# First attention: a new order of work on all engines, and exponentials divided by GpSimd for one head and by ScalarE for the other

**Profile.** The page is one execution under the profiler, slowest core; times in us unless marked ns, Lnnn a source line. Parts: engine busy times, 40 slices in busy tenths (PEclk is TensorE's granted clock), DMA queues, the critical chain, the costliest instruction groups (busy, mean ns, idle before and its releaser), DMA issues. The chain is left out here.

```text
span 2175.2 us, 26848 instructions
## 1 busy us (share of the span) xinstructions
PE 1548.9 (71%) x8265; PEld 970.1 (45%) x8265; DVE 1268.4 (58%) x2921; ACT 888.2 (41%) x1838; POOL 836.3 (38%) x564
## 2 busy tenths in 40 slices
PE   3777877787787887778768758969552755767766
PEld 2444543454445545445444435556242531222356
DVE  4654654555454565445545457436767248999844
ACT  3444444444453454344444326223210216554324
POOL 1353534444443343434443410100000521999725
PEclk9788987988997898898888878759665877898958
DMA  1000000000000000000000000000033121322022
GB/s 49 5 6 1 5 5 0 5 5 5 0 6 6 1 6 5 4 1 5 5 0 0 1 11 6 1 8 17 8 108 88 37 60 39 102 102 87 30 76 80
DMA packets 42464, 53.45 MB, mean 25 GB/s; under 512 B 8529, under 2 KB 29930, under 8 KB 42130
## 3 DMA queue, kind: packets, MB, share of 16 engines
q1 hardware_dynamic: 39634, 46.84, 7.0%
q0 software_dynamic: 2752, 5.65, 1.1%
HBM read 42.82 MB, written 9.26 MB: 24 GB/s over the span
## 5 line engine op out<-in xcount | busy, mean ns | idle before, releaser
L372 POOL TENSOR_TENSOR l0a_A<-l0a_A,l0a_share 128x256 f32<-128x256 f32 (+7 forms) x128 | 269.5, 2106 | 441.0 <-DVE l0a_share L932 441.0
L682 PE MATMUL l0a_tr<-main_ident,l0a_A 128*128 128x128 f32 x1152 | 206.9, 321 | 171.8 <-ACT l0a_FT L519 67.1
L485 ACT ACTIVATE l0a_A<-l0a_ring,l0a_low 128x512 f32<-128x512 f32 (+3 forms) x384 | 217.6, 577 | 269.8 <-DVE l0a_low L924 257.8
L682 PEld LDWEIGHTS l0a_tr<-main_ident,l0a_A 128*128 128x128 f32 x1152 | 156.3, 166 | 238.7 <-issue 163.0
L921 DVE TENSOR_REDUCE l0a_low_part<-l0a_ring 128x2 f32<-128x1024 f32 (+3 forms) x128 | 130.5, 1021 | 172.5 <-PE l0a_ring L665 138.4
L937 DVE COPY l0a_E<-l0a_tr 128x512 f32<-128x512 f32 (+1 forms) x160 | 101.2, 633 | 202.7 <-PE l0a_tr L682 202.7
L691 PE MATMUL l0a_agg<-l0a_E,l0a_F 128*64 128x512 f32 (+3 forms) x768 | 153.0, 538 | 26.5 <-ACT l0a_U L506 26.5
L2860 PE MATMUL mx_ysum<-mx_hst,main_ident 128*128 128x512 f32 x256 | 132.9, 653 | 41.3 <-POOL mx_hst L2979 33.6
L2994 POOL TENSOR_TENSOR mx_dBu<-mx_XI,mx_BB 128x1024 f32<-128x1024 f32 x64 | 139.5, 2207 | 50.0 <-DVE mx_DT L3034 50.0
L691 PE MATMUL l0a_agg<-l0a_E,l0a_VH 128*64 128x512 f32 (+3 forms) x768 | 154.4, 559 | 0.0
L491 ACT ACTIVATE l0a_E<-l0a_tr 128x512 f32<-128x512 f32 (+1 forms) x160 | 89.3, 558 | 159.5 <-PE l0a_tr L682 159.5
(11 more groups left out here) (507 smaller groups left out, 3579.0 us busy)
## 6 DMA issues: line engine op xcount, KB each, us to landing
mx_BB<-mx_brows SPq DMA_DIRECT2D x32, 512.0 KB, 3.5
l0a_wp<-in_wqkv SPq DMA_DIRECT2D x16, 192.0 KB
moe_rows<-moe_XR SPq DMA_DIRECT2D x2, 1032.0 KB
moe_Wg<-in_f_wg SPq DMA_DIRECT2D x8, 256.0 KB, 6.0
moe_Wu<-in_f_wu SPq DMA_DIRECT2D x8, 256.0 KB, 6.1
moe_Wd<-in_f_wd SPq DMA_DIRECT2D x8, 256.0 KB, 6.2
moe_Y<-rt_zeros SPq DMA_DIRECT2D x2, 1024.0 KB, 11.1
e_back<-moe_Y SPq DMA_DIRECT2D x8, 256.0 KB, 4.9
```

The source lines that it names most:

```text
L372: pool.tensor_tensor(a, a, spread(share[:, it, :], [P, 2, w]), ALU.mult).then_inc(shared, 1)
L485: act.activation(A[:, it % 3, h, c0:c0 + n], pair(k % 2)[:, h, 0:n], ACT.Exp, bias=low[:, it, h:h + 1], accum_out=sums[:, h:h + 1]).then_i ...
L682: mm = pe.transpose(tr[n % 2][:, at:at + P], A[:, it % 3, h, t * P:(t + 1) * P], ident[:, :])
```

**Timings so far.**

| | before |
|---|---|
| time, median of 3 runs (lowest to highest) | 2180.07 us (2178.55 to 2181.68) |
| the profiled execution: time, span | 2177.02 us, 2175.2 us |
| granted TensorE clock, mean over the span; from 100 to 1200 us | 0.824; 0.86 |
| busy from 100 to 1200 us: PE, DVE, ACT, POOL | 849.6, 577.8, 504.2, 468.5 us |
| all divisions on POOL (L372), 128 of them | 269.5 us, mean 2106 ns |
| all copies of E by ACT (L491), 160 of them | 89.3 us, mean 558 ns |

**Computes.**

```python
attn = jax.nn.softmax(sim.astype(jnp.float32), axis=-1)
out = jnp.einsum('bhij,bhjd->bhid', attn, v)
adj = jnp.clip(attn.reshape(b * HEADS, n, n) + jnp.eye(n), 0.0, 1.0)
deg = jnp.sum(adj, axis=-1, keepdims=True)
feats = v.reshape(b * HEADS, n, DHEAD)
for l in range(2):
    h = feats @ gnn_w[l] + gnn_b[l]
    h = jnp.einsum('bij,bjd->bid', adj, h) / deg
    feats = jax.nn.gelu(h + feats, approximate=False)
out = out + (feats @ lin_w + lin_b).reshape(b, HEADS, n, DHEAD)
out = out.transpose(0, 2, 1, 3).reshape(b, n, HEADS * DHEAD)
return layer_norm(out @ Wo, gamma_out)
```

**Change tried.** Every engine's list in the first attention gets a new order, in `body` and in `scores`. `shares` on GpSimd divides head 0 only; a new `shares` on ScalarE divides head 1, by a copy with a scale for each row. Transposes wait for both. The transposes of tile 6 and 7 (groups 12 to 19) move into the next body; the transposes and copies of FT (`turn_f`, `keep_ft`) move ahead of the scores, and `mix` and `keep_gl` to their start. The row maxima and the sums of a tile's two pieces lie side by side and are combined with a reduction instead of an operation on two tensors.

```diff
@@ GpSimd
             def shares(u, it):
                 pool.wait_ge(share_done, u * ST + (it + 1))
                 w = (it + 1) * P
-                a = A[:, it % 3, :, 0:w]
-                pool.tensor_tensor(a, a, spread(share[:, it, :], [P, 2, w]), ALU.mult).then_inc(shared, 1)
+                a = A[:, it % 3, 0, 0:w]
+                pool.tensor_tensor(a, a, share[:, it, 0:1].broadcast_to([P, w]), ALU.mult).then_inc(shared, 1)
...
@@ ScalarE
+            def shares(u, *tiles):
+                for it in tiles:
+                    act.wait_ge(share_done, u * ST + (it + 1))
+                    a = A[:, it % 3, 1, 0:(it + 1) * P]
+                    act.activation(a, a, ACT.Copy, scale=share[:, it, 1:2]).then_inc(shared_act, 1)
...
                     exps(u, 0)
                     exps(u, 1)
-                    turn_out(u, 0)
+                if second:
+                    keep_u2(g, 0)
+                if more:
+                    shares(u, 0, 1)
                     exps(u, 2)
                     exps(u, 3)
-                if second:
-                    keep_u2(g, 0)
-                if more:
-                    turn_out(u, 2)
+                if third:
+                    keep_gl(g, 0)
+                if more:
+                    shares(u, 2)
+                    turn_out(u, 0)
+                    shares(u, 3)
                     exps(u, 4)
                     exps(u, 5)
+                if third:
+                    keep_gl(g, 1)
+                if more:
+                    turn_out(u, 2)
+                    shares(u, 4)
+                    exps(u, 6)
+                    exps(u, 7)
                     turn_out(u, 4)
...
                 if more:
                     keep_v(u, 0)
+                if third:
+                    keep_ft(g, 0)
+                    keep_ft(g, 1)
+                if more:
                     keep_v(u, 1)
                 gelu1(g, 1)
                 scores(u if more else None, g, prev)
@@ TensorE, scores
                 if more:
-                    score(u, 2)
-                    turn(u, 0)
-                    score(u, 3)
-                    turn(u, 1)
-                if two:
-                    second(g, 1, 0, 1, 2)
-                if more:
-                    score(u, 4, 5)
-                    turn(u, 2, 3)
...
-                if three:
-                    for c in range(2):
-                        turn_f(g, c, u * NK + 3 if more else g * NK + NK)
...
+                    score(u, 2, 3)
                 if three:
                     pe.wait_ge(s1a_done, g * 2 + 2)
                     mix(g, 0)
                 if more:
+                    turn(u, 0, 1, prev=prev)
+                if two:
+                    second(g, 1, 0)
+                if more:
+                    score(u, 4, 5)
                 if three:
                     mix(g, 1)
                 if more:
+                    turn(u, 2, 3)
                 if two:
+                    second(g, 1, 1, 2, 3)
+                if more:
+                    score(u, 6)
...
                 if more:
+                    score(u, 8, 9)
+                    turn(u, 6, 7, 8)
                 if two:
                     product2(g, prev, 1)
                 if more:
-                    turn(u, 12, 13, 14, 15)
+                    score(u, 10, 11)
+                    turn(u, 9, 10, 11)
@@ TensorE, body
                 attend(g, 0)
                 if more:
+                    pe.wait_ge(exp_done, g * NEXP + (NEXP - 2))
...
+                    project(u, ring[0], 0, nb, q_ready)
                     pe.wait_ge(comp_hi, u + 1)
                     pe.wait_ge(comp_lo, u + 1)
-                turn(g, 16, 17)
...
+                turn(g, 12, 13)
                 if more:
                     pe.wait_ge(exp_done, (g + 1) * NEXP)
                     project(u, ring[1], 1, nb, k_ready)
+                turn(g, 14, 15)
                 product1(g, 0)
+                turn(g, 16, 17, 18, 19)
                 attend(g, 1)
                 if more:
                     values(u, nb, 0)
                 product1(g, 1)
+                if third:
+                    turn_f(g, 0)
+                    turn_f(g, 1)
                 if more:
                     values(u, nb, 1)
@@ VectorE
-                        dve.tensor_reduce(low_part[:, r, it - 4, :], src, AX_X, ALU.max, negate=True).then_inc(low_part_done, 1)
+                        dve.tensor_reduce(low_part[:, it - 4, :, r], src, AX_X, ALU.max, negate=True).then_inc(low_part_done, 1)
                         if r:
                             dve.wait_ge(low_part_done, u * ST + 2 * (it - 3))
-                            dve.tensor_tensor(low[:, it, :], low_part[:, 0, it - 4, :], low_part[:, 1, it - 4, :],
-                                              ALU.min).then_inc(low_done, 1)
+                            dve.tensor_reduce(low[:, it, :], low_part[:, it - 4, :, :], AX_X, ALU.min).then_inc(low_done, 1)
...
                 if more:
                     composite_lo(u)
+                turn_out(g, 13)
+                if more:
+                    keep_q_lo(u)
+                turn_out(g, 15)
+                if more:
+                    keep_k_lo(u)
+                turn_out(g, 17)
+                turn_out(g, 19)
                 own_share(g, 0)
                 own_factors(g, 0)
-                turn_out(g, 17)
...
                 out1(g, 0)
```

More of the change, by code:

```diff
@@ L222, in l0_attention @@
         low = sb("low", [P, ST, 2])
-        low_part = sb("low_part", [P, 2, ST // 2, 2])
+        low_part = sb("low_part", [P, ST // 2, 2, 2])
         total = sb("total", [P, ST, 2])
-        total_b = sb("total_b", [P, ST // 2, 2])
+        total_part = sb("total_part", [P, ST // 2, 2, 2])
         share = sb("share", [P, ST, 2])
@@ L244, in l0_attention @@
         score_ready, low_part_done, low_done = sem("score_ready"), sem("low_part_done"), sem("low_done")
-        exp_done, share_done, shared = sem("exp_done"), sem("share_done"), sem("shared")
+        exp_done, share_done, shared, shared_act = sem("exp_done"), sem("share_done"), sem("shared"), sem("shared_act")
         turned, turned_act, turned_dve = sem("turned"), sem("turned_act"), sem("turned_dve")
@@ L418, in body @@
             def body(g, prev, nb):
-                u = g + 1
-                if nb is not None:
+                u, more, third = g + 1, nb is not None, prev is not None
+                if more:
                     weights_lo(u)
@@ L434, in body @@
                     keep_vb(u, 1)
+                if third:
+                    out_sum(g, prev, 0)
+                if more:
                     shares(u, 4)
[L436 to L441, removed]
+                if third:
                     out_sum(g, prev, 1)
                 out2(g, 0)
-                if nb is not None:
+                if more:
+                    shares(u, 5)
+                out2(g, 1)
+                if more:
+                    shares(u, 6)
                     shares(u, 7)
-                out2(g, 1)
             def tail(n, at):
@@ L482, in exps @@
                 n = piece_end(k) - c0
-                sums = total_b[:, it - 4, :] if c0 else total[:, it, :]
                 for h in range(2):
+                    if it < 4:
+                        s = total[:, it, h:h + 1]
+                    else:
+                        s = total_part[:, it - 4, h, c0 // 512:c0 // 512 + 1]
                     act.activation(A[:, it % 3, h, c0:c0 + n], pair(k % 2)[:, h, 0:n], ACT.Exp, bias=low[:, it, h:h + 1],
-                                   accum_out=sums[:, h:h + 1]).then_inc(exp_done, 1)
+                                   accum_out=s).then_inc(exp_done, 1)
+            def shares(u, *tiles):
[3 more added lines that the diff above has]
+                    act.activation(a, a, ACT.Copy, scale=share[:, it, 1:2]).then_inc(shared_act, 1)
             def turn_out(u, n):
@@ L530, in scores @@
                     exps(u, 1)
-                    turn_out(u, 0)
-                    exps(u, 2)
-                    exps(u, 3)
                 if second:
@@ L536, in scores @@
                 if more:
-                    turn_out(u, 2)
+                    shares(u, 0, 1)
+                    exps(u, 2)
+                    exps(u, 3)
+                if third:
[4 more added lines that the diff above has]
+                    shares(u, 3)
                     exps(u, 4)
                     exps(u, 5)
+                if third:
+                    keep_gl(g, 1)
+                if more:
+                    turn_out(u, 2)
+                    shares(u, 4)
+                    exps(u, 6)
+                    exps(u, 7)
                     turn_out(u, 4)
@@ L543, in scores @@
                 if more:
[L544 to L548, removed]
-                if more:
                     turn_out(u, 6)
+                    shares(u, 5)
                     exps(u, 8)
                     exps(u, 9)
```

(94 more changed lines are left out.)

**Estimate beforehand.** The prediction took the first attention to be limited by where TensorE's fixed instruction list stands still. Gains of 124 and 20 us less 30 us for ScalarE's new work gave 114 us: 2066 us, between 1985 and 2160 us.

**Effect.** The kernel now needs 10.7% less time.

The changed kernel takes 1946.18 us (median of 3 runs, 1946.14 to 1946.40), against 2180.07 us before: ratio 0.8927, 95% interval 0.8907 to 0.8948.

The account below looks back on a forecast made before the run.

Parts of the forecast that it names:

- the sum: First attention: 124 us gained from waits, 20 us from shorter division waits, 30 us lost on ScalarE; 114 us in all.
- the sign of it: Profile before, end of a tile: TensorE has waited 5.18 us, then its eight transposes take 1.94 us; no gain counted.
- Both waits counted as gone in full: TensorE's transposes wait for ScalarE's copy of FT, its last product for that of T: 67.1 + 56.9 = 124 us gained.
- The held combine: VectorE's 128x2 combine, 1115 ns on average, ends only with GpSimd's division; a one-operand reduction was expected not to be held.
- The split division: GpSimd's divisions halve; ScalarE gets eight scaled copies of some 0.6 us, 4.8 us per pair, in a half idle list.
- 30 us of loss for ScalarE's new work: In ScalarE's list: the new scaled copies delay exponentials, set at 30 us against the gain.
- 20 us of gain for shorter waits: TensorE's transposes: about half of the 39.4 us that they wait for the division is gained, 20 us.
- The way to a slower kernel: VectorE's diagonal products delay the second aggregation, 5 us in 15 pairs: 2255 us at worst, 2215 us likelier; slower: chance 0.11.
- The sixteen diagonal products per pair: On VectorE, 408 ns each; half move behind the last copies of E and may delay the second aggregation some 3.3 us.

**Why the prediction was right in direction and missed the size.**

**The main cause is the new order of the engines' lists, with what TensorE's fewer pauses do to its clock.** With the new order alone, both heads divided on GpSimd and the pieces combined as two tensors as before, the kernel took 2014 us: 164 of the 234 us. Over fifteen pairs of heads TensorE's idle time fell by 91 us in it, and its products took 58 us less, at a granted clock of 0.92 instead of 0.86. Either of the two other parts, put on top of the order, brought it to 1938 to 1949 us, and both together to 1946 us, so that they are worth 65 to 76 us once, not twice. The lists of all engines were moved together; what TensorE's list alone gives was not run.

**The step that failed: the sum took TensorE's products at their old durations.** The forecast of 114 us counted waits alone. In the changed kernel TensorE's idle time over fifteen pairs fell by 125.6 us, near that; its busy time fell by another 91.5 us with nearly the same work, as the granted clock rose from 0.86 to 0.95. The prediction had the sign of it, eight transposes that took 1.94 us behind TensorE's pause for FT (the transposed features that a pair leaves to the next), and gave it no term. Before, the windows of one pair show 1.00 of full speed (2.4 GHz) ahead of that pause, in which TensorE stood for 5.2 us, and 0.50 (1.2 GHz) in the 3.3 us behind it, and 0.51 behind the pause for T (ScalarE's copy of the last product). That the pauses are the reason was tested by itself: with five products that nobody reads put into each pause of the kernel before, the clock behind them stayed at 1.00, the eight transposes took 1.06 us and the kernel took 2124 us, 53 us less, though no operand came earlier by the edit. The Trainium skill (TensorE: Matmul & The Clock Gate, Part 1: The HAM clock gate) says that the clock gate has two states, set by how busy TensorE has lately been; the trace agrees, with 1.00 and 0.50 on the two sides of a pause. The changed kernel makes one such pause itself: in one pair TensorE waits 2.98 us for GpSimd's low part of the next weights, and in the two windows of 2 us behind it the granted clock is 0.53 and 0.62.

**That the idle time came near the sum is partly luck.** The sum had 144 us of waits gone and 30 us lost. Over the fifteen pairs about 219 us of TensorE's waits went (FT and T, 118.8 us; the division, 48.7 to 0.9; ScalarE's copies of E, the transposed tiles, 36.0 to 7.9; its copies of an aggregation's result, 24.1), and about 95 us came: 45.8 us for the low part of the weights, 23 us more for exponentials, 14 us more for VectorE's copies of E and 11.6 us of aggregations for ScalarE's.

**Both waits counted as gone in full: too simple.** The prediction took the 124 us of waits for FT and T as the gain of moving those copies ahead. They did go, but with that move alone the kernel took 2112 us, only 65 us less: waits for the division rose from 48.7 to 83.0 us, those for ScalarE's copies of E from 36.0 to 59.5 us, and the clock went down to 0.84. The chain from scores over maxima, exponentials and division to transposes stayed (exponentials waited 223.0 us for combined maxima, 241.0 us before), and TensorE met it at the next transposes. With the whole order, in which transposes stand behind scores and aggregations of other tiles, the wait for the division is 2.7 us. That other part of the order was not run by itself; its share, 2112 - 2014 = 97 us, is a difference of two runs, and which of its moves counts stays open.

**The held combine: right.** A reduction with one operand took 157 ns in place of 1115 ns, beside a running division of GpSimd too. In the old order that alone gave 63 us (2115 us). In the new order with the division split, the two-tensor form costs nothing that can be measured (1938 us, intervals overlap): GpSimd's divisions are then about half as long, and a combine takes 560 ns. The Trainium skill (SBUF — State Buffer, Who interferes with whom) has it that an operation of VectorE with two SBUF inputs contends with a GpSimd operation that reads SBUF for a port pair, and that a reduction does not; the trace agrees: in the new order beside undivided divisions, the two-tensor form took 1669 ns and the reduction 157 ns.

**The split division: too dear in the sum.** I set 30 us of loss for ScalarE's new work and 20 us of gain for shorter waits. ScalarE's copies took more than I thought, 777 ns each and 99.5 us in all, and cost nothing that can be measured: with both heads divided on GpSimd again, and those copies away, the kernel took 1949 us. TensorE's wait for the division does vanish (0.9 us in the fifteen pairs), but so it does with one divider in the new order (2.0 us).

**The way to a slower kernel did not come.** The sixteen diagonal products per pair were expected to delay the second aggregation. Their mean fell from 408 to 287 ns. Before, most took as little (median 285 ns), but a few were held, up to 1455 ns: in one pair two that ran beside GpSimd's operations took 1.34 and 1.07 us. After, none took over 294 ns; in the pair looked at, GpSimd stands idle while they run. No wait of TensorE for them shows among its larger ones.

**What to carry to other kernels.**

When waits of TensorE are to be removed, add a second term to the sum: what the products behind each pause gain when the clock stays up; read the granted clock ahead of and behind a pause, and compare the same instructions. Moving one consumer ahead of a slow chain can hand the wait to the next consumer, here about half of it; in this kernel it went when the list held independent work while the chain ran. Two cures for one wait need not add: try each with the other taken out.

**What was not expected of the hardware.**

- Shorter pauses were followed by the low clock too. With only the copies of FT and T moved ahead, no pause of TensorE from 406 to 426 us was longer than 2.5 us. Yet the granted clock, 1.00 until a pause of 2.48 us that ended at 412.2 us, was 0.55 in the 7.6 us from then on and 0.50 in the 6.2 us behind those, with further pauses of 2.21 and 1.86 us.
- More work made the kernel faster: 120 unread products in fifteen pairs (240 matmul instructions), 107.6 us of TensorE's time, and 53 us less in all. TensorE's other products took 899.1 - 107.6 = 791.5 us, 59 us less than before.
- A two-tensor combine of 128x2 was held longest, 1669 ns on average, in the new order with GpSimd dividing both heads. There each of the 64 was held, the shortest for 1370 ns; in the old order some were not, and the shortest took 160 ns.
